# Moving a mixture-of-experts router into the next batch's attention, and expert slots from its last pairs into the tail

**Profiler page.** One profiled execution on the slowest core, in us unless ns is written; L12 is line 12 of the kernel. 1 busy time (PEld: TensorE's weight loads), 2 busy tenths in 40 slices (PEclk: granted clock), 3 DMA queues, 4 the chain that ended last, 5 costly groups with the idle time before them and its releaser, 6 DMA issues. The chain is left out here.

```text
span 2491.3 us, 37895 instructions
## 1 busy us (share of the span) xinstructions
PE 2095.4 (84%) x11408; PEld 1314.0 (53%) x11408; DVE 1443.7 (58%) x3602; ACT 996.8 (40%) x2036; POOL 887.1 (36%) x1242
## 2 busy tenths in 40 slices
PE   6988888888899999988898999988998989648840
PEld 4454545454656555555555565554656565436520
DVE  3555556566564646466666656576666666524445
ACT  2333343423445444434344454444454544314420
POOL 1114141414141313225253443535262534343346
PEclk8676767677989898978999898989899999869975
DMA  5010101112131213124233223334232424256655
GB/s 188 1 39 30 39 31 38 38 33 79 42 113 50 95 43 98 56 68 129 77 117 98 93 72 113 91 98 123 79 115 73 130 64 130 72 161 196 189 154 142
DMA packets 172241, 223.89 MB, mean 90 GB/s; under 512 B 21872, under 2 KB 151552, under 8 KB 170512
## 3 DMA queue, kind: packets, MB, share of 16 engines
q1 hardware_dynamic: 147472, 154.33, 19.8%
q0 software_dynamic: 24576, 67.14, 8.7%
HBM read 129.03 MB, written 100.75 MB: 92 GB/s over the span
## 5 line engine op out<-in xcount | busy, mean ns | idle before, releaser
L974 ACT ACTIVATE probs<-ps_t 128x512 f32<-128x512 f32 (+1 forms) x768 | 399.2, 526 | 657.7 <-PE ps_t L577 650.1
L583 PE MATMUL ps_s<-KT,QT 64*128 64x256 f32 (+2 forms) x1024 | 450.1, 483 | 39.9 <-DVE mmax L1219 17.1
L577 PE MATMUL ps_t<-QT,KT 64*128 64x256 f32 (+2 forms) x1024 | 404.3, 444 | 58.6 <-DVE mmax L1219 45.6
L1219 DVE TENSOR_REDUCE mmax<-ps_s 128x1 f32<-128x512 f32 (+1 forms) x512 | 316.4, 620 | 223.3 <-PE ps_s L587 209.4
L1775 POOL DMA_INDIRECT sorted_x<-h_tok,place_u x256 | 253.8, 991 | 362.3 <-DVE place_u L1522 297.8
L635 PE MATMUL ps_m<-w_exp,hT 128*128 x1280 | 354.0, 410 | 12.4 <-issue 10.2
L1752 POOL TENSOR_SCALAR_AFFINE_SELECT probs<-probs 128x384 f32<-128x384 f32 x256 | 135.3, 529 | 546.9 <-ACT probs L974 546.2
L1791 POOL DMA_INDIRECT yg<-sorted_y,row_y x256 | 250.8, 980 | 200.8 <-DVE xc L1281 105.9
L577 PEld LDWEIGHTS ps_t<-QT,KT 64*128 64x128 f32 x1024 | 190.5, 210 | 247.6 <-issue 196.3
L635 PEld LDWEIGHTS ps_m<-w_exp,hT 128*128 128x128 f32 x1280 | 231.2, 200 | 67.5 <-issue 43.9
L583 PEld LDWEIGHTS ps_s<-KT,QT 64*128 64x128 f32 x1024 | 209.3, 227 | 81.7 <-DVE mmax L1219 35.6
(11 more groups left out here) (175 smaller groups left out, 2981.5 us busy)
## 6 DMA issues: line engine op xcount, KB each, us to landing
xs<-sorted_x SPq DMA_DIRECT2D x320, 128.0 KB
sorted_y<-ye SPq DMA_DIRECT2D x160, 256.0 KB
x_in<-x SPq DMA_DIRECT2D x16, 512.0 KB, 4.4
x<-x SPq DMA_DIRECT2D x16, 512.0 KB, 3.9
x_dram<-x SPq DMA_DIRECT2D x16, 512.0 KB, 5.3
sorted_x<-zeros SPq DMA_DIRECT2D x64, 128.0 KB
xc<-x_dram SPq DMA_DIRECT2D x64, 128.0 KB
y<-xc SPq DMA_DIRECT2D x64, 128.0 KB, 2.6
```

Of the source, the lines that this page charges most:

```text
L577: t_last = mm(t_bank[:, at:at + SEQ - q0], KT[t_rows, t_pair, kt * P:(kt + 1) * P], QT[t_rows, t_pair, q0:SEQ], start=True, stop=True)
L583: mm(s_bank[:, at:at + n], QT[s_rows, p, qt * P:(qt + 1) * P], KT[s_rows, p, 0:n], start=True, stop=False, skip_group_check=True)
L974: nc.scalar.activation(probs[:, h % PROB_BUFS, at:at + n], ps_t[:, f % 2, 0:n], ACT.Exp, scale=SCALE)\
L1219: ins = nc.vector.tensor_reduce(mmax[:, h, qt:qt + 1], ps_s[:, f % 2, 0:(qt + 1) * P], AX_X, ALU.max)
```

**Old kernel.**

| | before |
|---|---|
| median of 3 runs | 2490.45 us (2488.4 to 2493.85) |
| the profiled execution, its own time / its span | 2493.37 us / 2491.3 us |
| granted TensorE clock, mean | 0.852 |
| busy TensorE / VectorE / ScalarE / GpSimd | 84% / 58% / 40% / 36% |
| DMA share of hardware queue / software queue | 19.8% / 8.7% |

**Task.**

```python
h = _layernorm(x) * (1 + ca) + sa
x = x + ga * attention(h, w_qkv, w_proj, b_proj)        # rope, causal softmax
h = _layernorm(x) * (1 + cb) + sb
scores = sigmoid(h @ router_weight.T)                   # 16 experts in 4 groups
# groups ranked by their two best (scores + router_bias); 2 groups kept; 4 best experts in them
w = scores[topk] / (scores[topk].sum() + 1e-20) * 2.5
for e in range(16):
    out += combine[:, e:e+1] * ((silu(h @ w_gate[e].T) * (h @ w_up[e].T)) @ w_down[e].T)
x = x + gb * out
```

**Patch.** The router's steps 0 to 24 of a batch move from its tail to pairs 0, 1 and 2 of the next batch's attention; the rank product and the placement follow in pair 3, the part's table in pairs 3 to 6. Scatters move to heads 8 to 13. `part_begin` moves from pair 4 to the tail. `plan()` puts one slot in each of pairs 0 to 5 of the part's batches behind the first (and of the next part's first), and tail slots at 4, 7, 1 and 6 in turn, then 3 and 5; pairs 6 and 7 get what is left over. Gathers have four buffers in place of two and run at heads 0 to 7. The first batch of part 2 combines nothing: seven batches in place of eight are combined in the loop over batches.

```diff
+ROUTER_PARTS = (((0, 1, 2), (3, 4), (5, 6, 7, 8), (9, 10, 11, 12, 13)),
+                ((14,), (15,), (16, 17), (18,)),
+                ((19,), (20,), (21, 22), (23, 24)))
...
-TAIL_PLACES = (4, 1)
-MORE_PLACES = (7, 3)
-BEGIN_PAIR = 4
-END_PAIR = 3
-SECOND_IN_PAIR = (7, 6)
+TAIL_PLACES = (4, 7, 1, 6)
+MORE_PLACES = (3, 5)
+BEGIN_PLACE = 4
+END_PAIR = 6
+RANK_PAIR = 3
+YG_BUFS = 4
+SCATTERS = {8: (0, 1, 2), 9: (3, 4, 5), 10: (6, 7, 8), 11: (9, 10, 11), 12: (12, 13), 13: (14, 15)}
...
-        pairs = [(b, p) for b in range(first, end) for p in range(PAIRS) if b > first or p > BEGIN_PAIR]
+        pairs = [(b, p) for b in range(first + 1, end) for p in range(PAIRS)]
...
-        wanted = [(b, p, 0) for b, p in pairs]
...
+        wanted = [(b, p, 0) for b, p in pairs if p < PAIRS - 2]
+        for u in TAIL_PLACES + MORE_PLACES:
+            wanted += [(b, PAIRS, u) for b in range(first, end) if b > first or u >= BEGIN_PLACE]
+        wanted += [(b, p, 0) for b, p in pairs if p >= PAIRS - 2]
...
-        if PART_OF[pending[0]] <= PART_OF[b] - 2:
+        behind = PART_OF[b] - PART_OF[pending[0]]
+        if behind >= 3 or behind == 2 and b > PART_FIRST[PART_OF[b]]:
...
-        yg = sb("yg", [P, 2, TOP_K, DIM])
+        yg = sb("yg", [P, YG_BUFS, TOP_K, DIM])
...
 # TensorE, values()
                     if g == 0:
                         pe.wait_ge(v_ready.sem, v_ready.at(b, TILES))
-                        if b:
-                            pe.wait_ge(placed.sem, placed.at(b - 1, 1))
-                        if b and PART_OF[b] != PART_OF[b - 1]:
-                            pe.wait_ge(table_ready.sem, PART_OF[b])
+                    if g == 1 and b:
+                        pe.wait_ge(placed.sem, placed.at(b - 1, 1))
+                    if g == 2 and b and PART_OF[b] != PART_OF[b - 1]:
+                        pe.wait_ge(table_ready.sem, PART_OF[b])
...
 # TensorE, attention() and tail()
                     step(h1, 0)
+                    if p == RANK_PAIR and b:
+                        pe.wait_ge(ot_ready.sem, ot_ready.at(b, 1))
+                        rank(b - 1)
...
-                rank(b)
-                if more:
...
+            rank(LAST)
+            pe.wait_ge(placed.sem, placed.at(LAST, 1))
...
 # VectorE, attention()
+                    def router_part(i):
+                        if b and p < len(ROUTER_PARTS):
+                            route(b - 1, *ROUTER_PARTS[p][i])
...
+                    router_part(0)
                     if ahead:
                         row_max(b, p + 2, 1)
                         row_max(b, p + 2, 2)
                     if slots:
                         gate(slots[0])
+                    router_part(1)
                     if ahead:
                         row_max(b, p + 2, 3)
                     if slots:
                         up(slots[0])
+                    router_part(2)
                     if ahead:
                         row_max(b, p + 2, 4)
                         row_max(b, p + 2, 5)
                         maxima(b, p + 2)
...
+                    router_part(3)
+                    if p == RANK_PAIR and b:
+                        place_tokens(b - 1)
...
-                    if b in COMBINE and p >= 5:
-                        weigh(COMBINE[b], p - 5)
+                    if b in COMBINE and p >= 6:
+                        weigh(COMBINE[b], 2 * p - 12)
+                        weigh(COMBINE[b], 2 * p - 11)
...
 # VectorE, tail(): route(b, 0, ... 24) and place_tokens(b) between the last slots are gone
-                route(b, 0, 1, 2)
                 units(10)
-                route(b, 3, 4, 5, 6, 7, 8, 9, 10)
                 units(11)
...
+            route(LAST, *range(25))
+            place_tokens(LAST)
...
 # GpSimd, attention()
-                    for i in range(2):
-                        if b and p < TILES:
-                            scatter(b - 1, p, (2 * i, 2 * i + 1))
-                        if c is not None and p >= TILES:
-                            gather(c, p - TILES, (2 * i, 2 * i + 1))
-                        mask_probs(b, 2 * p + i)
...
+                for h in range(HEADS):
+                    if c is not None and h < 2 * TILES:
+                        gather(c, h // 2, (2 * (h % 2), 2 * (h % 2) + 1))
+                    if b and h in SCATTERS:
+                        for i in SCATTERS[h]:
+                            scatter(b - 1, i // TOP_K, (i % TOP_K,))
+                    mask_probs(b, h)
```

More of the change, by code:

```diff
@@ L80, in plan @@
         first, end, last = PART_FIRST[k], PART_FIRST[k] + PARTS[k], k + 1 == len(PARTS)
-        pairs = [(b, p) for b in range(first, end) for p in range(PAIRS) if b > first or p > BEGIN_PAIR]
+        pairs = [(b, p) for b in range(first + 1, end) for p in range(PAIRS)]
         if not last:
             pairs += [(end, p) for p in range(END_PAIR + 1)]
-        wanted = [(b, p, 0) for b, p in pairs]
-        wanted += [(b, PAIRS, u) for u in TAIL_PLACES for b in range(first, end)]
-        wanted += [(b, PAIRS, u) for u in MORE_PLACES for b in range(first, end)]
-        wanted += [(b, p, 1) for p in SECOND_IN_PAIR for b in range(first, end)]
+        wanted = [(b, p, 0) for b, p in pairs if p < PAIRS - 2]
+        for u in TAIL_PLACES + MORE_PLACES:
+            wanted += [(b, PAIRS, u) for b in range(first, end) if b > first or u >= BEGIN_PLACE]
+        wanted += [(b, p, 0) for b, p in pairs if p >= PAIRS - 2]
         q = FIRST_DUO[k - 1]
@@ L344, in build @@
         ye_ready = signal("ye_ready", 1)
-        gathered = signals("gathered", 16 * TOP_K)
+        gathered = signals("gathered", 16 * TOP_K, YG_BUFS)
         xc_loaded = signals("xc_loaded", 16)
@@ L368, in gathers_done @@
         def gathers_done(eng, batches):
-            for i in range(2):
-                eng.wait_ge(gathered[i].sem, gathered[i].at(batches * TILES // 2, 0))
+            for i in range(YG_BUFS):
+                eng.wait_ge(gathered[i].sem, gathered[i].at(batches * TILES // YG_BUFS, 0))
         def left_tile(s):
@@ L492, in batch @@
                 for p in range(PAIRS):
[L493 to L500, removed]
+                    if b in COMBINE and p == 6:
+                        load_residual(COMBINE[b], 0)
+                        load_residual(COMBINE[b], 1)
                     for q in PAIR_SLOTS.get((b, p), []):
                         slot(q)
-                    if b in COMBINE and p >= 6:
-                        store_out(COMBINE[b], p - 6)
-                        load_residual(COMBINE[b], p - 4)
+                    if first and p == 5:
+                        fill_pads(k - 1)
+                    if first and k >= 2 and p == END_PAIR:
+                        store_rows(FIRST_DUO[k - 1] - 1)
                 for u in range(TAIL_SLOTS):
+                    if first and u == BEGIN_PLACE:
+                        part_begin(k - 1)
                     if (b, u) in TAIL_SLOT:
                         slot(TAIL_SLOT[b, u])
-                    if b in COMBINE and u in (2, 4):
-                        store_out(COMBINE[b], 1 + u // 2)
+                    if b in COMBINE and u in (0, 1):
+                        store_out(COMBINE[b], u)
+                        load_residual(COMBINE[b], 2 + u)
+                    if b in COMBINE and u in (4, 6):
+                        store_out(COMBINE[b], u // 2)
                 if b == LAST:
@@ L752, in attention @@
                         slot_b(slots[1])
-                    if p == 0 and b and PART_OF[b] != PART_OF[b - 1]:
+                    if p == 5 and b and PART_OF[b] != PART_OF[b - 1]:
+                        pe.wait_ge(ot_ready.sem, ot_ready.at(b, 2))
                         table_rows(PART_OF[b - 1])
@@ L756, in attention @@
                         part_end(PART_OF[b] - 2)
-                    if p == BEGIN_PAIR and b and PART_OF[b] != PART_OF[b - 1]:
-                        part_begin(PART_OF[b - 1])
                 if b < LAST:
@@ L874, in tail @@
                     qkv(n, 3)
+                if b and PART_OF[b] != PART_OF[b - 1]:
+                    part_begin(PART_OF[b - 1])
                 tail_unit(8)
@@ L1261, in weigh @@
                 n = combine_no(c, t)
-                ve.wait_ge(gathered[n % 2].sem, gathered[n % 2].at(n // 2 + 1, 0))
+                ve.wait_ge(gathered[n % YG_BUFS].sem, gathered[n % YG_BUFS].at(n // YG_BUFS + 1, 0))
                 w = w_tok[:, PART_OF[c] % 3, tile_in_part(c, t), :]
-                y = yg[:, n % 2, :, :]
+                y = yg[:, n % YG_BUFS, :, :]
                 ts(y[:, 0, :], y[:, 0, :], w[:, 0:1], None, ALU.mult).then_inc(summed.sem, 1)
@@ L1273, in add_stream @@
                 n = combine_no(c, t)
-                y = yg[:, n % 2, TOP_K - 1, :]
+                y = yg[:, n % YG_BUFS, TOP_K - 1, :]
                 ve.wait_ge(summed.sem, summed.at(n + 1, 0))
@@ L1327, in attention @@
                     ahead = p + 2 < PAIRS
```

(71 more changed lines are left out.)

**After the run.** Slower: a run takes 2.2% more time than it did.

The changed kernel takes 2545.29 us (median of four runs, 2539.54 to 2550.82), the kernel before 2489.46 us beside it. The ratio is 1.0221, with a 95% interval of 1.0191 to 1.025: slower by about 55 us.

The account below looks back on a forecast made before the run. The sixteen batches in sequence, each bound by TensorE, were taken to bound the kernel. -5.5 + 3 - 3 + 3 = -2.5 us a batch, twelve times -30, plus 8 at the end, gave -22: 2468 us, range 2425 to 2510.

Parts of the forecast that it names:

- -5.5 us in pairs 6 and 7: Pairs 6 and 7 of a batch: two slots leave, worth 8 us, counted as 5.5 us saved.
- +3 and -3 in the two stretches of the tail: Tail: one slot costs about 3 us beyond the idle time it fills; the former router stretch shortens by 3 us.
- +3 in pairs 0 to 3: Pairs 0 to 3: the router's 4 us in pair 0 overrun VectorE, costing 3 us a batch in all.
- +8 us at the end: Behind the loop: one more batch combined over the last part, and the last router waiting for two slots, +8 us.
- its way to the other side, 2525 us: Late scatters stall pairs 4 to 6 by 4 us more, pair 0 overruns fully: +2.5 us a batch; slower 0.29.
- no term: Clock: a busier tail may raise it, lighter pairs may lower it; nothing was added to the sum.
- the shortfall from 8 to 5.5 us: Pairs 4 and 5: GpSimd sets the pace, six scatters and four mask selects taking about 9.9 us against 8.
- The router out of the tail, -3 us a batch: Tail stretch where the router ran: its 8.8 us of VectorE work leave, shortening it 3 us despite one added slot.
- The other tail stretch: The tail's other stretch: one added slot costs about 3 us more than the idle time it fills.

Follow-up runs that it names:

- the same square of four kernels: Late placement, scatters and changed end; steps 0 to 24 in tail/pairs 0 to 2: slots in all pairs 0.9995/1.0104, slots moved 1.009/1.0221 of before.

**Why the prediction was wrong.**

It forecast 2468 us, faster, with 2425 to 2510 as range; 2545 us was measured. For a batch it added up -5.5 us in pairs 6 and 7, +3 and -3 in the two stretches of the tail and +3 in pairs 0 to 3, and +8 us at the end. So it gave the sum the wrong sign, and its way to the other side, 2525 us, was too short as well.

**The main cause.** TensorE does the same work and waits longer: over batches 4 to 14, the ones with slots ahead of the last, it is idle for 33.5 us more and the time grows by 32.8, while the time at half clock (1.2 GHz) stays nearly the same (310.5 and 317.6 us); behind the last logits 26.9 us more pass. Two parts of the change cost about half each. Moving the router's steps 0 to 24 from the tail to pairs 0 to 2 costs 0.9 to 1.3%, 23 to 33 us: with them back in the tail the changed kernel takes 2516.9 us in place of 2545.3, and where the slots stay in all eight pairs the same step gives 2492.0 in place of 2521.8. Moving the slots from pairs 6 and 7 to the tail costs as much, 0.9 to 1.3%, by the other sides of the same square of four kernels; alone in the kernel before it costs 14 us. With both undone, and placement, scatters and end as changed, the time is 0.9995 of before.

**Pairs 6 and 7, -5.5 us a batch: the step that failed.** Pairs 5 to 7 together, where the gain of two slots has to show, gave back 23.5 us over batches 4 to 14, 2.1 a batch. The size was right only where the clock was the same: with 10.2 us at half clock in both kernels, these pairs of batch 10 took 32.95 us before and 27.11 after, those of batch 5 32.6 and 27.1. But the prediction took "no term" for the clock, and there the rest of the gain went: over the eleven batches the time at half clock in pairs 5 to 7 rose from 61 to 157 us, and TensorE's idle time there from 18 to 38 us. In pairs 6 and 7 of batch 10 the clock was granted at 0.73 in place of 1.00, so part of the stretch ran at 1.2 GHz in place of 2.4, after TensorE had been busy 6.79 of 7.98 us in pair 5 and had waited 0.77 us for ScalarE's exponentials. What this costs is seen within one execution of the changed kernel with the router's steps back in the tail: the same TensorE instructions of pairs 6 and 7 took 15.1 us at full clock in four batches and 19.1 us with 10.2 us at half clock in four others, about as long as these pairs of batch 10 took before, at full clock, with their slots in them. The prediction put the shortfall from 8 to 5.5 us on GpSimd, by six scatters in pair 4 and six in pair 5. That was not seen: TensorE's value products waited 1.7 us for masks in the whole changed kernel. The Trainium skill, "TensorE: Matmul & The Clock Gate", section on the HAM clock gate, says that the gate follows how busy TensorE has been and knows only half and full rate. The trace agrees in direction, 0.73 in the emptied pairs, but not by the stretch alone: 0.74 also stands in a stretch of the kernel before in which TensorE was busy 13.00 of 13.00 us. That stretch was also misplaced: the prediction counted it to pairs 6 and 7, but by the cuts used here it is pair 5, and pairs 6 and 7 had been at full clock in all eleven batches.

**The router out of the tail, -3 us a batch.** The stretch behind the logits went from 197.0 to 201.2 us over eleven batches, +0.4 a batch, in place of -3, though its idle fell from 38.8 to 15.4 us. With the router's steps gone the time at half clock also fell there, from 87.0 to 10.1 us, and with the stretch ahead of pair 0 (93.8 to 74.3) this balances what pairs 5 to 7 lost in clock. The gain was real and was spent on more slots than I had counted: slots 5 to 7, which come behind the logits, are taken 25 times in these batches where they were taken 5 times. The other tail stretch cost 1.0 us a batch, less than the 3 predicted. Over the eleven batches pairs 5 to 7 and the stretch behind the logits each missed their terms by 37 us; the other tail stretch was 22 us better than its term.

**Pairs 0 to 3, +3 us a batch: right in sum, but not in place.** They cost 35.5 us over eleven batches, 3.2 a batch. The overload of pair 0 was there (VectorE busy 8.81 of 9.22 us). The largest single piece, 24.1 us in pair 3 (2.5 in batch 10), was not foreseen: the placement's 1.4 us stand in the serial chain between the maxima and the next pair's fills, with 1.2 us of rank product beside them. Moving placement ahead of a row reduction that waits anyway, with the slots in all eight pairs, took 11.2 of 24.5 us of idle away; the time went from 2521.8 to 2515.2 us, within the noise. Pair 4, not in the sum, grew by 16.0 us, 10 of them in batches 8 and 12, where this pair had no slot before and has one now; the stretch ahead of pair 0 shrank by 10.9.

**What the steps in pairs 0 to 2 cost beyond their own idle.** With the slots in all eight pairs, the profiled executions with the steps in the pairs and in the tail have the same idle over batches 4 to 14 (145.0 and 145.3 us), and differ by 45 us in time and 86 us in time at half clock, 44 of these in pair 5. In the changed kernel the same step took pair 5 from 65.8 to 31.8 us at half clock. So half clock in pair 5 goes together with the steps in pairs 0 to 2. That the small waits in pairs 0 and 1 lead to it is not shown.

**The end, +8 us.** It was 27. The last batch's router begins 13.2 us after its logits, behind the last slots; put back into the tail it gave 10.7 us (8.5 behind the last logits in the profiled executions). The additional batch combined behind the loop lengthens the last part's slots by 16.4 us in the trace; alone in the kernel before, it cost 4 us net, 9 at most. I had taken the router's delay as that of two slots, 4 us each, and the additional gathers as nearly free.

Of 55 us, then: 26 (15 to 37) by the router's move alone with the changed end in it, 14 (8 to 19) by the slots alone, 11 by the last router behind slots that only the two together put there (with the router alone moved, the end takes 338.2 us and not 349.1). These make 51; the remaining 4 are within the intervals. The 14 hold a wait for masks behind gathers that the changed kernel does not have, so this split is a rough one.

**What to carry to other kernels.**

Work removed from a full stretch may be paid back in clock, 4 us of 15 here: before counting it as a gain, ask what the engine will wait for there, and price the stretch at both clocks. Before inserting small steps on a second engine, look for the serial chain that joins two iterations and put them beside it, in a gap in which that engine waits, never into it. A time at half clock is worth a column of its own when two traces are compared, and so are several executions, since it moves between them.

**What was not expected of the hardware.**

The half clock moves between executions of one unchanged kernel, and between batches of one execution. The kernel with the router alone moved took 2511 and 2514 us at a mean granted clock of 0.862, and 2530 and 2535 at 0.853 and 0.849. In steady batches of two kernels pair 5 took 8.1 us at a clock of 1.00 or 11.1 at 0.69 with the same instructions of TensorE.

The clock also fell in stretches in which TensorE was shown busy all the time, as over most of pair 5 of batch 9 of the kernel before, 13.00 of 13.00 us at 0.74. So the busy share of the slow stretch itself does not tell whether it will be slow. In the 46.00 us ahead of it the engine had been at 1.00 and busy 43.85. In the next batch of that kernel it was busy 10.25 of 12.01 us in pair 4, at 1.00, and then had 0.63 in pair 5 while busy 13.54 of 13.77 us.
